# Four graph layers on 16 graphs: weight-vector products, value bias and elu in another form, the order lists redrawn, and one more wait on SP

### What is the reference?

```python
h = x @ W;  e = leaky_relu(h @ a_src + (h @ a_dst).T)      # 512 x 512 for each graph
attn = softmax(where(adj, e, -big));  out = attn @ h
```

### What was edited?

- **Products** of weights and vectors: the vectors are widened on POOL to 32 columns (each of the two vectors repeated 16 times) and become the stationary operand; the turned weights are the moving operand, 256 columns wide (128 for w2t). Four heads write the four groups of 32 partitions of one bank. ACT copies the rows out, PE transposes them (4 + 1 transposes), and ACT copies the columns behind W2, W3 and W4.
- **Bias:** bv is loaded as a column, and broadcast as the stationary operand; its two transposes and a copy of DVE go.
- **Elu:** ACT forms relu(-x/z) from PSUM with the negated reciprocal, which DVE makes, and then the exponential; DVE scales the tile out of PSUM. One step of ACT in each half goes, one of DVE comes.
- **Warm-up:** 16 transposes in place of 36, and the wait for `s_early` stands ahead of the first product with weights, and no longer ahead of the first transposes of x.
- **SP** waits for `s_early` (w0t, a0, W0) behind the issue of the adjacency and ahead of x of graph 1 and everything after it.
- **The lists** of all five engines are redrawn.

```diff
--- before.py
+++ after.py
     "pe":
-        "2a0 1w0 1a0 1a1 1a0 1a1 1a0 2a1 3a0 1a1 2a0 2a1 1w0 3a1 2g0 1w0 2g0 1y0 1g0 3y0 3w0 1g0 1w0 1g1 1w0 1p0 1g1 "
+        "2a0 1w0 3a0 2a1 1a0 1a1 1a0 1a1 1a0 1a1 2a0 2a1 1w0 3a1 2g0 3w0 2g0 1y0 1g0 2y0 1w0 1g0 1y0 1p0 1g1 1p0 1g1 "
...
     "act":
-        "2a0 1w0 1a0 1a1 1a0 1a1 4a0 1a1 6a0 1a1 1a0 1a1 1a0 11a1 3g0 2y0 1g0 1y0 3g0 1y0 1g0 1w0 2g0 1g1 3g0 1p0 2g0 "
+        "2a0 1w0 6a0 1a1 1a0 1a1 5a0 2a1 1a0 4a1 1a0 6a1 1w0 2a1 1g0 1w0 2g0 1y0 2g0 2w0 1y0 1g0 1y0 3g0 1y0 1g1 1p0 "
...
-WARM_UP = 36
+WARM_UP = 16
...
+        product_rows, product_rows_2 = rzx[:, :, :].rearrange("p t c -> p (t c)"), rzbg[:, 0:P]
+        wide_a3 = rzbg[:, P:3 * P].rearrange("p (k h d) -> p k h d", k=K, h=H3)
+        wide_a4, wide_a2 = (rzbg[:, K * DH * n:K * DH * (n + 1)].rearrange("p (k d) -> p k d", k=K) for n in (6, 7))
...
                 load(dst, name, s_early)
             sp.dma_start(zb[:, 0:T * N].bitcast(I32), adj).then_inc(s_adj, 16)
+            sp.wait_ge(s_early, 16 * N_EARLY)
             for b in range(1, B):
                 sp.dma_start(xb[:, b], x[b]).then_inc(x_loaded[b], 16)
-            for dst, name in ((A2, "a2"), (A3, "a3"), (A4, "a4"), (hts[:, 0:T * N], "w3t"),
-                              (whf_flat[:, 2 * P:2 * P + K * D], "w2t"), (whb_flat[:, 0:T * N], "w4t")):
+            for dst, name in ((A2, "a2"), (A3, "a3"), (A4, "a4")):
+                load(dst, name, s_vectors)
+            for dst, name in ((hts[:, 0:T * N], "w3t"), (whf_flat[:, 2 * P:2 * P + K * D], "w2t"), (whb_flat[:, 0:T * N], "w4t")):
                 load(dst, name, s_turned)
             for dst, name in ((BQK, "bqk"), (WQ, "wq"), (WK, "wk"), (WV, "wv")):
                 load(dst, name, s_qkv)
             def late_loads():
-                for dst, name in ((bv_rows, "bv"), (WO, "wo"), (BO, "bo"), (W2, "w2"), (W3, "w3"), (W4, "w4"), (FF1, "f1"),
+                sp.dma_start(BV[:, :], w["bv"][0, :].rearrange("(k p) -> p k", k=K),
+                             allow_slow_non_contiguous=True).then_inc(s_w, 16)
+                for dst, name in ((WO, "wo"), (BO, "bo"), (W2, "w2"), (W3, "w3"), (W4, "w4"), (FF1, "f1"),
                                   (B1, "b1"), (FF2, "f2"), (B2, "b2"), (GAMMA, "gamma"), (BETA, "beta")):
                     load(dst, name, s_w)
...
             pe.wait_ge(s_id, 2)
...
-            pe.wait_ge(s_early, 16 * N_EARLY)
...
             def first_weights():
+                pe.wait_ge(s_early, 16 * N_EARLY)
...
             def attention_weights():
                 pe.wait_ge(s_turned, 16 * N_TURNED)
+                pe.wait_ge(vectors_spread, 3)
                 job = jobs["w", 0, "products", 0, 0]
                 free(job)
-                for k in range(K):
-                    for o in range(K):
-                        pe.matmul(job.bank[:, 2 * k:2 * k + 2], w2t[:, o, k * P:(k + 1) * P], A2[:, o, :],
-                                  start=o == 0, stop=o == K - 1)
-                for k in range(K):
+                for o in range(K):
                     for h in range(H3):
-                        c = 2 * K + 8 * k + 2 * h
-                        for o in range(K):
-                            last = pe.matmul(job.bank[:, c:c + 2], w3t[:, h, o, k * P:(k + 1) * P], A3[:, o, h, :],
-                                             start=o == 0, stop=o == K - 1)
-                        if h % 2 == 1:
-                            if (k, h) == (K - 1, H3 - 1):
-                                last.then_inc(job.full, 1)
-                            yield
+                        pe.matmul(job.bank[DH * h:DH * (h + 1), 0:D], wide_a3[:, o, h, :],
+                                  w3t[:, h, o, :], start=o == 0, stop=o == K - 1)
+                for o in range(K):
+                    for g in range(H3):
+                        last = pe.matmul(job.bank[DH * g:DH * (g + 1), D:2 * D], wide_a4[:, o, :],
+                                         w4t[:, o, g * D:(g + 1) * D], start=o == 0, stop=o == K - 1)
+                last.then_inc(job.full, 1)
+                yield
                 job = jobs["w", 0, "products", 0, 1]
                 free(job)
-                for k in range(H3 * K):
-                    for o in range(K):
-                        last = pe.matmul(job.bank[:, 2 * k:2 * k + 2], w4t[:, o, k * P:(k + 1) * P], A4[:, o, :],
-                                         start=o == 0, stop=o == K - 1)
-                    if k % 2 == 1:
-                        if k == H3 * K - 1:
-                            last.then_inc(job.full, 1)
-                        yield
+                for o in range(K):
+                    for k in range(K):
+                        last = pe.matmul(job.bank[DH * k:DH * (k + 1), 0:P], wide_a2[:, o, :],
+                                         w2t[:, o, k * P:(k + 1) * P], start=o == 0, stop=o == K - 1)
+                last.then_inc(job.full, 1)
+                yield
+                for n, (rows, source, blocks) in enumerate(((P, product_rows, 4), (K * DH, product_rows_2, 1))):
+                    job = jobs["w", 0, "columns", 0, n]
+                    drained(jobs["w", 0, "products", 0, n])
+                    free(job)
+                    for i in range(blocks):
+                        last = pe.transpose(job.bank[:, i * P:i * P + rows], source[0:rows, i * P:(i + 1) * P],
+                                            ident[0:rows, 0:rows])
+                    last.then_inc(job.full, 1)
+                    yield
             def value_bias():
                 pe.wait_ge(s_w, 16 * N_LOADS)
-                job = jobs["w", 0, "columns", 0, 0]
-                free(job)
-                for k in range(K):
-                    last = pe.transpose(job.bank[:, k * P:(k + 1) * P], bv_rows[:, k * P:(k + 1) * P], ident[:, :])
-                last.then_inc(job.full, 1)
-                yield
-                drained(job)
                 job = jobs["w", 0, "sum", 0, 0]
                 free(job)
                 for k in range(K):
-                    last = pe.matmul(job.bank[:, 0:D], bv_columns[:, k * P:(k + 1) * P], WO[:, k, :],
+                    last = pe.matmul(job.bank[:, 0:D], BV[:, k:k + 1].broadcast_to([P, P]), WO[:, k, :],
                                      start=k == 0, stop=k == K - 1)
...
             def attention_weights():
                 job = jobs["w", 0, "products", 0, 0]
+                yield from evacuate(job, product_rows, job.bank[:, :])
+                job = jobs["w", 0, "products", 0, 1]
+                yield from evacuate(job, product_rows_2[0:K * DH, :], job.bank[0:K * DH, 0:P])
+                job = jobs["w", 0, "columns", 0, 0]
                 act.wait_ge(job.full, job.count)
-                act.activation(W2[:, :, D:], job.bank[:, 0:2 * K].rearrange("p (k c) -> p k c", k=K), ACT.Copy)
-                act.activation(W3[:, :, :, D:], job.bank[:, 2 * K:2 * K + 2 * H3 * K]
-                               .rearrange("p (k h c) -> p k h c", k=K, h=H3), ACT.Copy).then_inc(job.drained, 1)
-                yield
-                job = jobs["w", 0, "products", 0, 1]
-                yield from evacuate(job, W4[:, :, D:], job.bank[:, 0:2 * H3 * K].rearrange("p (k c) -> p k c", k=H3 * K))
+                columns = job.bank[:, :].rearrange("p (l k h c r) -> p l k h c r", l=2, k=K, h=H3, c=2)
+                act.activation(W3[:, :, :, D:], columns[:, 0, :, :, :, 0], ACT.Copy)
+                act.activation(W4[:, :, D:].rearrange("p (g k) c -> p k g c", k=K), columns[:, 1, :, :, :, 0],
+                               ACT.Copy).then_inc(job.drained, 1)
+                yield
+                job = jobs["w", 0, "columns", 0, 1]
+                yield from evacuate(job, W2[:, :, D:], job.bank[:, 0:K * DH].rearrange("p (k c r) -> p k c r", k=K, c=2)[:, :, :, 0])
...
                 for half, part in enumerate("de"):
                     job = jobs["c", b, "attn", H3, half]
                     act.wait_ge(job.full, job.count)
+                    low = exc[b][:, half * HALF * D:(half + 1) * HALF * D]
                     for n, t in enumerate(TILES[part]):
-                        last = act.activation(outs[b][:, t, :], job.bank[:, n * D:(n + 1) * D], ACT.Copy,
-                                              scale=RZ["c"][:, b, t:t + 1])
-                    last.then_inc(job.drained, 1)
-                    yield
-                    low = exc[b][:, half * HALF * D:(half + 1) * HALF * D]
-                    x = outs[b][:, TILES[part].start:TILES[part].stop, :].rearrange("p t d -> p (t d)")
-                    act.wait_ge(job.drained, job.count)
-                    act.activation(low, x, ACT.Relu, scale=-1.0).then_inc(elu_low["c"].of(b), 1)
+                        last = act.activation(low[:, n * D:(n + 1) * D], job.bank[:, n * D:(n + 1) * D], ACT.Relu,
+                                              scale=minus_recips[:, b, t:t + 1])
+                    last.then_inc(elu_low["c"].of(b), 1)
```

(24 more changed lines are left out.)

38 lines of the change are left out of this document (20 added, 18 removed), and 38 rows, old and new, of the table TURNS.

### Where does the old version spend its time?

How to read it: one execution, slowest core, us unless ns; L and a number is a source line. 1 busy time by engine, 2 the same in 40 slices (tenths; PEclk the granted TensorE clock), 3 DMA queues, 4 the chain that set the end, 5 groups by cost and what they waited for, 6 DMA issues and landing times. The chain is left out here.

```text
span 352.0 us, 5002 instructions; the slowest of 8 cores (344.0 to 352.0 us)
## 1 busy us (share of the span) xinstructions
PE 312.3 (89%) x1646; PEld 217.0 (62%) x1646; DVE 211.5 (60%) x551; ACT 204.9 (58%) x467; POOL 32.7 (9%) x35
## 2 busy tenths in 40 slices
PE   8679999998995879599999989999899999997870
PEld 8659667455453547266575657578576765786650
DVE  0136565477879998986938571705456383308485
ACT  2387254469773597477548892327799484227720
POOL 0102010000020000105010000100000210011222
PEclk9889995599999699899999999999999999999997
DMA  6899005225067367567421331001341422000002
GB/s 174 276 310 291 13 2 121 49 70 118 4 153 164 86 153 166 121 137 180 102 60 41 81 81 40 0 0 28 93 93 44 103 64 58 0 0 2 0 30 89
DMA packets 29720, 31.66 MB, mean 90 GB/s; under 512 B 3840, under 2 KB 27648, under 8 KB 29312
## 3 DMA queue, kind: packets, MB, share of 16 engines
q1 hardware_dynamic: 29696, 31.35, 35.7%
HBM read 9.32 MB, written 1.05 MB: 29 GB/s over the span
## 5 line engine op out<-in xcount | busy, mean ns | idle before, releaser
L810 PE MATMUL b_ring<-ptb,whb 128*128 128x512 f32 x128 | 56.8, 594 | 1.4 <-issue 0.9
L1022 ACT ACTIVATE Zg<-Zg,GQ 128x512 f32<-128x512 f32 x48 | 34.2, 716 | 21.6 <-DVE GQ L1282 21.5
L810 PEld LDWEIGHTS b_ring<-ptb,whb 128*128 128x128 f32 x128 | 23.9, 190 | 28.1 <-issue 27.7
L1293 DVE STREAM_TRANSPOSE Sg<-Zg 128x512 f32<-128x512 f32 x56 | 36.7, 689 | 3.1 <-DMA ptg<-Sg 1.6
L1282 DVE CUSTOM_DVE_ANT_1 Zg<-s_ring,mask 128x512 f32<-128x512 f32 x48 | 30.6, 681 | 8.7 <-PE s_ring L827 8.7
L730 PE MATMUL b_ring<-W,xtb 128*128 128x258 f32 x128 | 31.3, 386 | 0.3 <-ACT Zb L991 0.2
L740 PE MATMUL s_ring<-W,ht 128*128 128x258 f32 x128 | 29.1, 381 | 0.8 <-DVE ht L1331 0.8
L730 PEld LDWEIGHTS b_ring<-W,xtb 128*128 128x128 f32 x128 | 23.4, 191 | 7.6 <-issue 1.9
L740 PEld LDWEIGHTS s_ring<-W,ht 128*128 128x128 f32 x128 | 24.0, 190 | 5.4 <-DVE ht L1331 1.0
L1268 DVE CUSTOM_DVE_ANT_1 Zb<-Zb,mask 128x512 f32<-128x512 f32 x24 | 15.2, 689 | 19.0 <-ACT Zb L991 19.0
L1047 ACT ACTIVATE ex<-ht 128x1024 f32<-128x1024 f32 x8 | 8.5, 1063 | 22.5 <-DVE ht L1367 18.3
(11 more groups left out here) (221 smaller groups left out, 606.7 us busy)
## 6 DMA issues: line engine op xcount, KB each, us to landing
ptg<-Sg SPq DMA_DIRECT2D x96, 128.0 KB, 2.7
ptb<-Sb SPq DMA_DIRECT2D x48, 128.0 KB, 2.6
W<-w_dram SPq DMA_DIRECT2D x2, 1024.0 KB, 14.0
ptb<-Sg SPq DMA_DIRECT2D x16, 128.0 KB, 2.6
xb<-x_dram SPq DMA_DIRECT2D x2, 512.0 KB, 6.6
Zb<-adj_dram SPq DMA_DIRECT2D x1, 1024.0 KB, 8.3
ht<-w3t_dram SPq DMA_DIRECT2D x1, 1024.0 KB, 10.6
whb<-w4t_dram SPq DMA_DIRECT2D x1, 1024.0 KB, 13.7
```

Source lines behind the costliest of these rows:

```text
L810: last = pe.matmul(job.bank[:, :], whb[:, h % 2, j, k * P:(k + 1) * P], back_pt("b", b, h)[:, :, :, j, :].rearrange("p a t r -> p t a r"), ...
L1022: act.activation(z, z, ACT.Exp, bias=GQ[:, q % 2, g:g + 1], scale=-1.0, accum_out=zs1[:, t, HG * m + g:HG * m + g + 1]).then_inc(probs["g" ...
L1293: dve.transpose(S[p][:, half, :, tile].rearrange("p c j r -> p c (j r)"), by_c(Z[p][:, t])).then_inc(turned(p, n, t)[0], 1)
```

### What were the times without the change?

| | us |
|---|---|
| time, median of 3 runs | 354.33 (353.46 to 354.68) |
| the profiled execution, its own time | 354.15 |
| its span on the slowest core, core 0 | 352.0 |
| spans of the other cores | 344.0 to 350.9 |
| busy on core 0: PE, DVE, ACT, POOL | 312.3, 211.5, 204.9, 32.7 |

### Faster or slower?

The edit saved 4.4% of the run time.

The changed kernel takes 339.11 us, the median of four runs (337.15 to 339.56), beside 354.5 for the kernel before (353.46 to 355.1): a ratio of 0.956, with a 95% interval of 0.951 to 0.960. The forecast was 337.3 in a range of 331.5 to 346.5, so the time is 1.8 us above it. Ratios leave disturbed runs out and medians do not, so where both stand the ratio is the number to read.

What follows compares the result with a forecast made beforehand. PE was taken to set the end over most of the span, partly at a fallen clock. Span 352.0 - 7.8 (clock) - 4.0 (products) - 4.2 (start) - 1.0 (end) = 335.0 us, so time 337.3, range 331.5 to 346.5.

Steps and rivals of the forecast that it cites:

- The clock: Layer 1, 50 to 70 us: without 2-column products among the scores the long clock fall goes, gaining 7.8 us (0 to 8.0).
- The products: Weight-vector products made wide: PE loses 5.5 us of work, of which 4.0 arrives (0 to 5.5).
- DVE takes over: Rival: DVE sets the pace, so products and end bring nothing and the start half; 344.4 us, chance 0.10.
- The start: Layer 0: graph 0's sums no longer stand behind graph 1's x, and warm-up is shorter; gain 4.2 us (3.2 to 5.4).
- A cold start: Rival: with shorter warm-up, layer 0's first PE work behind W0 runs at 1.2 GHz, 3.1 us more; 340.0 us, chance 0.05.
- SP's wait: Loads at the start: holding graph 1's x and later loads until W0 has landed costs nothing.
- Elu and the end: Last attention and output: an ACT scaling goes and the fourth maximum comes earlier; gain 1.0 us (up to 1.4).
- The fourth maximum: Last attention: moved to the other three, about 2.4 us earlier, of which PE could use 0.6.
- The signs: Trace marks if right: clock 1.00 from 35 to 80 us on most cores, spans within 3 us, WO at 91 to 92.

Runs made afterwards that it cites:

- the two exceptions of the table: Cores 6 and 7 of the changed kernel with a warm-up of 36 transposes instead of 16; 341.95 us, ratio 0.959.
- The recast alone: Kernel before with only the weight-vector products made wide, at the old ones' places; 349.35 us, ratio 0.984.
- runs on either side: SP's wait taken out of the changed kernel: 338.68 us, 0.954 (0.956 with it); put into the kernel before: 355.38 us, 0.998.

### Why the prediction came out as it did

- **The clock** (7.8): right. In the traces of four kernels with 2-column products 30 of 32 cores fell to 0.50 between 30 us and WO, and with the wide ones none of 64; the two exceptions of the table are at 0.81. Narrow ones put back bring the fall to 8 of 8, among the scores and in front of them. So the narrow rows bring it on. That their absence is enough holds for the new orders; in the old ones 7 of 40 cores without a trace still look as if they fell. In the kernel before it cost 8.0 us on the slowest core, 6.3 in the median.
- **The products** (4.0): the number came out, 4.65, by luck; the step is wrong. It took PE's freed 5.5 us for gained as far as DVE could keep up, reading DVE's share of 10 us stretches. The recast alone gives 0.35 at the full clock. The old orders had been laid around PE's narrow products, and the waits that these had covered appear. The rival "DVE takes over" was near the mechanism for these orders, though neither DVE (46.26 of 59.95 us) nor ACT is full: PE waits for single steps of theirs. The new orders took these waits away, which the prediction did not cost.
- **The start** (4.2): right in the median, 4.3, with the first maximum at 12.14 (12.4 predicted) and layer 1's first transposes at 29.8 (core 2) to 33.6 (core 4), 32.4 predicted. In the kernel before, the orders bring 2.7 of it and the warm-up 1.8. Its spread was not foreseen: the W product starts between 5.80 and 7.45 us. On four cores it waits for W0, by up to 0.36 us. On core 4, the slowest, it waits for nothing: x lands 0.23 late, and its transposes take 1.97 us instead of 1.04. Core 4 then has a clock of 0.71 in 10 to 20 us, and gains 2.7 only.
- **The rival "A cold start"** (3.1 us) was set aside on a misread row: the 1.00 in the first 10 us says nothing of the time ahead of the first change of the clock. The earlier trace rows show it: the warm-up takes 0.17 us a transpose, the eight behind it 0.13. With 16 transposes of warm-up the slow work reaches those of x on five of eight cores (1.24 to 1.97 us) and costs up to 0.93. It ended by 7.4 us, ahead of most of the work that the rival had priced.
- **SP's wait** (nothing): right, by runs on either side.
- **Elu and the end** (1.0): wrong, and of the wrong sign. The recast is worth 0.72, within the 0 to 1.4 given, but the redrawn order behind the last attention takes 1.04 back; the net is 0.3 lost, and the span ends 0.35 later still behind DVE's last step. The fourth maximum, moved forward, brought 0.07 (from the first to the second half of the attention 4.84 us instead of 4.91) where 0.6 was allowed.
- **What had no term.** From WO to the last attention the medians lose 2.6 us, which the prediction put at nothing, though the orders are redrawn there too: 3.9 more up to graph 1's WO and 6.6 less behind it. The 6.6 belong to the orders and not to the products: the wide products in the old orders leave it at 161.0 to 161.2, and the old ones in the new orders have 155.2 to 156.4. Which move of the lists brings it was not tried. On the slowest core the falls hide the gain: 220.92, with 8.5 us lost to the clock up to graph 1's WO, against 216.88 on core 3, with 5.1.
- **The total.** That it lies 1.8 us from the forecast is in part luck: in the medians the 2.6 us without a term, and 0.65 in the products' one, stand against 1.5 too much for the clock and 1.7 for the end.
- **The signs.** The clock of 1.00 from 35 to 80 us came. WO at 87.8 to 91.6 was a little ahead of the 91 to 92 named. The spans lie within 3 us on seven cores, not on eight: 331.2 to 337.6. No wait stands ahead of the products or of the bias product.

The span of the profiled run is 2.6 us above the 335.0 of the sum: 1.5 by the start of the slowest core, 1.4 by the end, 0.6 from WO to the last attention, less 0.65 in the products' term and 0.2 in the clock's. Its time is 0.45 above the median, and time and span lie 0.2 closer together than before.

### What carries over to other kernels?

Read the time that a change brings off marks that every core passes, not off the total: where the clock is the same and no load is awaited, distances here agree within 0.02 to 0.1 us on eight cores, while the total scatters by 2. Work taken off a full engine in an order written by hand is gained only when the order is redrawn with it; the old order keeps the others' waits where the work was. Long rows of 2-column matmuls cost more than their own time.

### What did the runs show of the hardware?

- TensorE's clock fell to 1.2 GHz within a row of 2-column matmuls that kept PE busy for 10.00 of 10 us (0.50 in 30 to 40 us, 32 records in 6.97 us). TensorE also began the kernel at that level: 16 transposes in 3.67 us, and eight in 1.97 on core 4 against 1.04 on core 2. The Trainium skill, "TensorE: Matmul & The Clock Gate" (Part 1), says that the default state is throttled and that activity releases the throttle. At the start the trace agrees. In the narrow row the profile counts the engine as busy and the clock still fell, so a busy row of the profile does not say that the clock is kept.
- Such falls cost what the stretch allows: 0.93 us for each microsecond of (1 - clock) from WQ to WO (3.4 cost 3.1, 6.8 cost 6.3, 8.5 cost 8.0), and about 0.6 from graph 0's WO to graph 1's, where DVE is at 9.86 of 10 us for a part of the way.
- A POOL addition of 128x512 held a DVE maximum of the same size back by 1.02 us, 1.71 instead of 0.69.
